# Turned groups in a two-pass pair-interaction kernel: fourteen instead of sixteen, GpSimd's order by due dates, the first layer's weight split at items 40 to 70

## The chip, the cores and the metric

One core of a Trainium2 chip runs the kernel. The metric is the device time of one execution in microseconds; lower is better. The engines are named as in the profile: PE is TensorE (PEld its weight loads), DVE is VectorE, ACT is ScalarE, POOL is GpSimd, SP is SyncE, which here only issues DMAs.

## The reference

A batch of 512 samples has 40 ids each. Every id picks a row of 64 floats from its table. Each of the 780 pairs of rows gives one number through a 64x64 matrix of its own; these numbers and 16 dense values go through three small layers.

```python
e = stack([tbl_f[ids[:, f]] for f in range(40)], axis=1)        # 512 x 40 x 64
z = einsum('bie,fie,bif->bi', e[:, rowidx], param, e[:, colidx])  # 512 x 780
h = concatenate([z, dense_ctx], axis=1)                          # 512 x 796
h = maximum(h @ W_top1 + b_top1, 0)                              # 512 wide
h = maximum(h @ W_top2 + b_top2, 0)                              # 256 wide
y = h @ W_top3
```

## The kernel before

**Passes and couples.** The batch is cut into two halves, and the whole pair work is done once per half (`PASSES`, `PASS_BT` = 2 tiles of 128 samples). Two neighbouring fields form a couple, so a pass has 20 couples and the program 40 (0 to 19 in the first pass, 20 to 39 in the second). POOL gathers a couple with four indirect DMAs (`gather`, L413); PE transposes the rows (L562), and ACT copies them from PSUM to `e_pairs` (L456). That step is "T" in the order; from couple 14 on it takes two couples at once.

**Items.** The pair work is cut into 100 items per pass, M0 to M199 in all. Each is a matmul step of PE into one of three PSUM buffers (`U_SLOTS`) and one multiply of DVE, which reads PSUM. There are four kinds:

- F and X: PE multiplies weights by transposed rows (L580), DVE multiplies the result by transposed rows (L501), and PE sums the products by a selection matrix (L606, step "S").
- B ("turned", batch on the partitions): PE multiplies the transposed rows by weights (L592), DVE multiplies by the gathered rows (L513), and ACT sums each of 16 column blocks by an activation with an accumulator (L468, step "R"). `b_prod` has three buffers.
- G: like B, with DVE's multiply at L519, but POOL sums, by six halving adds over two items at a time (`fold`, L428 and L435). `g_prod` has four buffers, that is two folds; DVE waits for the fold two groups earlier before it writes.

A group (c, m) of eight pairs of fields by couple is done as F or B, or as X in the first pass and G in the second. `G_GROUPS` lists the 16 groups of that last sort. Items are laid out by `items_of_a_pass`, which spreads B and G evenly over a pass.

**Orders.** `schedule` writes one list of steps, and PE, ACT and DVE each walk through it in order, so that an engine that waits at one step holds up all its later ones. "W" is the split of the first layer's weights: ACT rounds 128x1024 of them to `w1_hi` (L461), and DVE subtracts to get `w1_lo` (L535). It is done four times, behind items 4 to 7 (`W1_AT`). The raw weights lie in the space of `g_prod`; SP loads them behind the third weight chunk, after it has waited for couple 2's rows (L386). "C" turns the sums of B and G groups into rows for the first layer (L626).

POOL has an order of its own: couples in order, and a fold ahead of a gather where the fold's second item comes before the item at which the gather's buffer is free, or over 30 items before the item that needs the couple (`GATHER_LEAD`). In the second pass it comes to: gathers up to couple 33, fold 0, couples 34 and 35, folds 1 to 4, couples 36 and 37, folds 5 and 6, couples 38 and 39, folds 7 to 15.

Of the kernel before, what the change touches and what calls it, by code (L numbers as in the profile page):

```python
# [7 lines left out]
P = 128  # L8
# [19 lines left out]
B_GROUPS = [(c, 0) for c in range(7, 19)]  # L30
G_GROUPS = [(4, 0), (5, 0), (6, 0)] + [(c, 4) for c in range(8, 19)] + [(19, 0), (19, 4)]
KEPT, KEPT_LAST = 4, 8
B_RANGES, G_RANGE = [(14, 94), (6, 97)], (3, 91)

# [5 lines left out]
def items_of_a_pass(p):  # L40
    f = []
    for c in range(1, COUPLES):
        turned = [m + x for group, m in B_GROUPS + G_GROUPS if group == c for x in range(4)]
        if p == 0:
            f += [("X", (c, m, x)) for group, m in G_GROUPS if group == c for x in range(2)]
        ms = [m for m in range(c - c % 2) if m not in turned]
        f += [("F", ((c, c, m, m), (c, c, m + 1, m + 1))) for m in ms[::2]]
        if c % 4 == 3:
            f.append(("F", ((c - 2, c - 2, c - 3, c - 3), (c, c, c - 1, c - 1))))
            f.append(("F", ((c - 3, c - 2, c - 3, c - 2), (c - 1, c, c - 1, c))))  # L50


    b = [("B", (c, m, i)) for c, m in B_GROUPS for i in range(PASS_BT)]
    g = [("G", (c, m, i)) for c, m in G_GROUPS for i in range(PASS_BT)] if p else []
    total, items, come, bs, gs = len(f) + len(b) + len(g), [], 0, 0, 0
    for at in range(total):
        if even(at, gs, len(g), *G_RANGE) and g[gs][1][0] <= come + 2:
# [62 lines left out]
Z_WINDOWS = 16  # L120
ZF = -(-NF // Z_WINDOWS)
ZX = ZF
ZA = ZX + 2 * len(G_GROUPS) // Z_WINDOWS
DENSE_COL = 16 * len(B_GROUPS)
FOLDS = 6
ZC = -(-(DENSE_COL + DENSE) // P)
ZB = ZA + ZC
W1_CHUNKS = -(-ZB // 2)
assert 2 * len(G_GROUPS) % Z_WINDOWS == 0


def pair_index(i, j):
# [10 lines left out]
WEIGHT_RING, G_RING, PROD_RING, B_RING, FOLD_RING = 6, 8, 7, 3, 4  # L143
BEHIND, SUM_BEHIND = 3, 2
LEAD = 7
W1_AT = [4, 5, 6, 7]
GATHER_LEAD = 30

GROUPS = [(c,) for c in range(14)] + [(c, c + 1) for c in range(14, PASSES * COUPLES, 2)]
STARVED, EARLY_GROUPS = 9, 12
GROUP_OF = {c: g for g, cs in enumerate(GROUPS) for c in cs}


def item_bank(n):
# [24 lines left out]


def block_ends(n):
    return window(n)[1] == Z_WINDOWS - 1 or kind(n) == "F" and OF["F"].index(n) % NF == NF - 1


def ended(n):
# [45 lines left out]
KEPT_COUPLES = [c for c in range(PASSES * COUPLES) if rows_kept(c)]  # L233


TURNS = [("B", x, [n for n in OF["B"] if B_GROUPS.index(ALL[n][1][:2]) <= 8 * x + 7][-1]) for x in range(ZC)]
TURNS += [("G", x, OF["G"][Z_WINDOWS * (x + 1) - 1]) for x in range(ZA - ZX)]
TURNS.sort(key=lambda x: x[2])


def schedule():

    steps, groups, taken, done, late, turned = [], 0, 0, 0, [], 0
    for n in range(ALL_ITEMS):
        while groups < len(GROUPS) and group_at(min(n + 1, ALL_ITEMS - 1) if STARVED <= groups < EARLY_GROUPS else n) >= groups:  # L250
            if groups < STARVED:
                steps += [("S", x) for x in SUMS[done:taken]]
                done = taken
            steps.append(("T", groups))
            groups += 1
        while late and n > late[0] + SUM_BEHIND:
            steps.append(("R", late.pop(0)))
        steps.append(("M", n))
        if n in W1_AT:
            steps.append(("W", W1_AT.index(n)))  # L260
        taken += kind(n) in "FX"
        if kind(n) == "B":
            late.append(n)
        size = session(done) if done < taken else 1
        if taken - done >= size and n >= SUMS[done + size - 1] + BEHIND:
            steps += [("S", x) for x in SUMS[done:done + size]]
            done += size
            if EARLY_GROUPS <= groups < len(GROUPS) and group_at(min(n + LEAD, ALL_ITEMS - 1)) >= groups:
                steps.append(("T", groups))
                groups += 1  # L270
            elif groups == len(GROUPS) and turned < len(TURNS) and n >= TURNS[turned][2] + 8:
                steps.append(("C", turned))
                turned += 1
    steps += [("R", x) for x in late] + [("S", x) for x in SUMS[done:taken]]
    return steps + [("C", x) for x in range(turned, len(TURNS))]


def build(nc, tables, ids, chunks, w1, ident, sel, dense, b1, w2, b2, w3, out):
# [6 lines left out]
    with ctx:  # L285
# [87 lines left out]
        def _(sp):  # L373
            sp.dma_start(ids_sb[:], ids).then_inc(ids_in, 16)
            sp.dma_start(ident_sb[:], ident).then_inc(ident_in, 16)
            for c in range(ALL_CHUNKS):
                if c >= WEIGHT_RING:
                    sp.wait_ge(u_done, LAST_USE[c - WEIGHT_RING] + 1)
                sp.dma_start(weights[:, c % WEIGHT_RING, :], chunks[c]).then_inc(weights_in[c % WEIGHT_RING], 16)
                if c == 0:  # L380
                    sp.dma_start(sel_sb[:], sel).then_inc(sel_in, 16)
                if c == 2:

                    sp.wait_ge(kept_in[2], 16 * 2 * PASS_BT)
# [15 lines left out]
        @block.gpsimd  # L400
        def _(pool):
            nc.gpsimd.memset(z_cols[:, :, DENSE_COL + DENSE:], 0.0).then_inc(z_zeroed, 1)
            pool.wait_ge(ids_in, 16)

            def gather(n):
# [12 lines left out]
            def fold(g):  # L418
# [13 lines left out]
                x, w = g // (Z_WINDOWS // 2), 4 * (g % (Z_WINDOWS // 2))  # L432
# [5 lines left out]
            g = 0  # L438
            for n in range(PASSES * COUPLES):
                need = min(x for x in range(ALL_ITEMS) if group_at(x) >= GROUP_OF[n])  # L440
                free = STEPS.index(("T", buffer_free(n))) if buffer_free(n) is not None else 0
                while g < len(G_GROUPS) and (STEPS.index(("M", OF["G"][PASS_BT * g + 1])) < free
                                             or OF["G"][PASS_BT * g + 1] + GATHER_LEAD < need):
                    fold(g)
                    g += 1
                gather(n)
            for x in range(g, len(G_GROUPS)):
                fold(x)

        @block.scalar  # L450
        def _(act):
            for what, n in STEPS:
# [8 lines left out]
                    nc.scalar.copy(w1_hi[:, n, :], w1_raw[:, n, :]).then_inc(w1_hi_done, 1)  # L461
                elif what == "R":
                    (c, m, i), b = ALL[n][1], count(n) - 1
                    bt, col = PASS_BT * (n // ITEMS) + i, 16 * B_GROUPS.index((c, m))
                    act.wait_ge(prod_done, n + 1)
                    for x in range(16):
                        part = b_prod[:, b % B_RING, x // 8, x % 8, :]
                        last = nc.scalar.activation(part, part, ACT.Copy, accum_out=z_cols[:, bt, col + x:col + x + 1])  # L468
                    last.then_inc(summed, 1)
                elif what == "C":  # L470
                    act.wait_ge(turned, n + 1)
# [80 lines left out]
        def _(pe):  # L552
# [56 lines left out]
                last.then_inc(reduced, 1)  # L609

            def turn_sums(n):
                which, x, _ = TURNS[n]
                if n == 0:
                    pe.wait_ge(e_done, len(GROUPS))
                    pe.wait_ge(z_zeroed, 1)
                    pe.wait_ge(dense_in, 16)
                else:
                    pe.wait_ge(zc_lo_done, n)
                if which == "B":
                    pe.wait_ge(summed, count(TURNS[n][2]))  # L620
# [126 lines left out]
```

## Time and profile before

| | |
|---|---|
| median of 3 runs | 357.93 us (356.07 to 359.67) |
| the profiled execution | 357.11 us |
| its span, first to last instruction | 355.3 us |
| PE busy | 306.0 us (86%) |
| DVE busy | 247.4 us (70%) |
| ACT busy | 207.2 us (58%) |
| POOL busy | 239.9 us (68%) |

Matmuls overlap and their ends are modelled, so a busy PE is not PE at its peak. The shares are averages over stages with different limits: the start (to about 55 us), the rest of the first pass (to about 175 us), the second pass (to about 324 us) and the three layers.

### The profile page before, as it was taken

Reading aid. Unit: us, or ns where it says so; the run is one execution under the profiler, and the core shown is the slowest. Engines: PE = TensorE matmul, PEld = TensorE weight load, DVE = VectorE, ACT = ScalarE, POOL = GpSimd, SP = SyncE. Lnnn points to the kernel's source line nnn. Section 1 sums busy time; section 2 is a strip of 40 time slices with the busy share of each in tenths; the row PEclk is TensorE's granted clock in tenths of the full one; section 3 lists DMA queues with packets and bytes.
Section 4 is the critical chain, followed back from the end, with each engine's and each line's share of the span. In section 5 each row is a group of like instructions: output and inputs, shape, how many; then the busy total and the mean of one; then the engine's idle time right before and its main releaser. Section 6 shows DMA issues by size and latency. Waiting matters only on the chain.

```text
span 355.3 us, 7659 instructions
## 1 busy us (share of the span) xinstructions
PE 306.0 (86%) x2448; PEld 180.9 (51%) x2448; DVE 247.4 (70%) x231; ACT 207.2 (58%) x1576; POOL 239.9 (68%) x261
## 2 busy tenths in 40 slices
PE   0147678999999999999989969994939999999997
PEld 0024444565665666656745435452524455466874
DVE  0014576779899888998878759985828999996010
ACT  1000400777996997999114957974744878893010
POOL 5777877777777777777505799889799787760000
PEclk9999999999999999999999998997887999999999
DMA  6176222434344344444323231430511431000000
GB/s 209 29 248 245 60 81 87 116 119 147 88 144 145 94 138 144 123 130 132 105 95 122 81 128 62 137 130 7 160 42 60 129 112 59 1 2 3 2 0 0
DMA packets 14999, 34.79 MB, mean 98 GB/s; under 512 B 4720, under 2 KB 5488, under 8 KB 14960
## 3 DMA queue, kind: packets, MB, share of 16 engines
q1 hardware_dynamic: 9840, 29.06, 23.9%
q0 software_dynamic: 5120, 5.25, 6.9%
q8 instruction: 20, 0.33, 0.4%
q14 instruction: 19, 0.16, 0.1%
HBM read 34.29 MB, written 0.00 MB: 97 GB/s over the span
## 4 chain that ended last, share of the span: by engine, by line
PE 53%; POOL 19%; issue 5%; DVE 5%; ACT 3%; DVEq 0%
PE psum L580 21%; POOL g_prod L428 12%; PE psum L592 11%; PE psum L606 11%; POOL gathered L413 6%; ACT b_prod L468 2%; PE psum L562 2%; DVE prod L501 2%; PE psum L667 2%; PE psum L661 2%; PE psum L660 2%; PE psum L659 2%; DVE g_prod L519 1%; DVE b_prod L513 1%; POOL g_cols L435 1%
## 5 line engine op out<-in xcount | busy, mean ns | idle before, releaser
L468 ACT ACTIVATE b_prod<-b_prod 128x64 f32<-128x64 f32 x768 | 183.9, 242 | 32.9 <-DVE b_prod L513 32.7
L501 DVE TENSOR_TENSOR prod<-psum,e_pairs 128x1024 f32<-128x1024 f32 x120 | 142.9, 1217 | 51.6 <-PE psum L580 51.4
L468 ACT ACTIVATION_READ_ACCUMULATOR b_prod<-b_prod 128x1 f32 x768 | 144.8, 189 | 0.0
L580 PE MATMUL psum<-e_pairs,weights 64*128 64x256 f32 x960 | 129.1, 402 | 6.3 <-ACT e_pairs L456 3.4
L413 POOL DMA_INDIRECT gathered<-in_tbl,ids_sb x112 | 108.5, 969 | 33.7 <-issue 32.9
L580 PEld LDWEIGHTS psum<-e_pairs,weights 64*128 64x128 f32 x960 | 93.9, 195 | 50.3 <-issue 38.8
L428 POOL TENSOR_TENSOR g_prod<-g_prod 128x1024 f32<-128x1024 f32 (+4 forms) x80 | 81.9, 1024 | 26.1 <-DVE g_prod L519 21.1
L592 PE MATMUL psum<-weights,e_pairs 64*128 64x512 f32 x320 | 87.1, 641 | 14.2 <-DVE g_prod L519 13.4
L606 PE MATMUL psum<-prod,sel_sb 128*32 128x256 f32 x960 | 63.7, 387 | 6.1 <-DVE prod L501 6.1
L513 DVE TENSOR_TENSOR b_prod<-psum,kept 128x1024 f32<-128x1024 f32 x48 | 58.4, 1216 | 5.5 <-PE psum L592 5.5
L456 ACT COPY e_pairs<-psum 128x256 f32<-128x256 f32 (+1 forms) x27 | 12.8, 472 | 83.2 <-PE psum L562 83.1
L592 PEld LDWEIGHTS psum<-weights,e_pairs 64*128 64x128 f32 x320 | 31.0, 199 | 38.3 <-issue 36.6
L606 PEld LDWEIGHTS psum<-prod,sel_sb 128*32 128x32 f32 x960 | 25.5, 109 | 42.4 <-DVE prod L501 18.1
L519 DVE TENSOR_TENSOR g_prod<-psum,kept_last 128x1024 f32<-128x1024 f32 x24 | 29.3, 1219 | 19.0 <-POOL g_cols L435 16.8
L413 POOL DMA_INDIRECT kept<-in_tbl,ids_sb x32 | 30.3, 948 | 11.4 <-issue 9.5
L562 PE MATMUL psum<-ident_sb,kept 128*128 128x128 f32 x16 | 4.0, 360 | 20.7 <-DMA kept<-in_tbl,ids_sb 20.7
L413 POOL DMA_INDIRECT kept_last<-in_tbl,ids_sb x16 | 15.1, 943 | 4.9 <-issue 4.9
L562 PEld LDWEIGHTS psum<-ident_sb,kept 128*128 128x128 f32 x16 | 2.0, 172 | 23.1 <-issue 23.1
L545 DVE TENSOR_SCALAR e_pairs<-psum,b_sb 128x512 f32<-128x512 f32 x2 | 1.5, 752 | 17.0 <-PE psum L661 17.0
L519 DVE TENSOR_TENSOR g_prod<-psum,kept 128x1024 f32<-128x1024 f32 x8 | 9.7, 1218 | 2.9 <-PE psum L592 2.9
L477 ACT ACTIVATE e_pairs<-psum,b_sb 128x512 f32<-128x512 f32 x2 | 1.4, 688 | 17.1 <-PE psum L661 17.1
L659 PE MATMUL psum<-z_hi,w_hi 128*128 128x512 f32 x28 | 11.0, 392 | 0.0
(35 smaller groups left out, 101.3 us busy)
## 6 DMA issues: line engine op xcount, KB each, us to landing
weights<-in_chunks SPq DMA_DIRECT2D x50, 512.0 KB
g_prod<-in_w SPq DMA_DIRECT2D x4, 512.0 KB, 5.9
gathered<-in_tbl,ids_sb POOLq DMA_INDIRECT x112, 2.4
kept<-in_tbl,ids_sb POOLq DMA_INDIRECT x32, 2.5
e_pairs<-in_w SPq DMA_DIRECT2D x1, 512.0 KB
kept_last<-in_tbl,ids_sb POOLq DMA_INDIRECT x16, 2.5
ids_sb<-in_idx SPq DMA_DIRECT2D x1, 80.0 KB, 1.9
ident_sb<-in_ident SPq DMA_DIRECT2D x1, 64.0 KB, 1.9
```

The source lines that it names most:

```text
L413: pool.indirect_dma_start(out=rows[i][:, EMB * (k % 2):EMB * (k % 2 + 1)], out_offset=None, in_=tables[k], in_offset=bass.IndirectOffsetOn ...
L428: nc.gpsimd.tensor_tensor(part[:, :, 0:size], part[:, :, 0:size], part[:, :, size:2 * size], ALU.add)\
L456: nc.scalar.copy(e_pairs[:, c % COUPLES:c % COUPLES + size, batch_half(c // COUPLES)], psum[:, E_BANK, 0:HALF * size].rearrange("p (c b) - ...
L468: last = nc.scalar.activation(part, part, ACT.Copy, accum_out=z_cols[:, bt, col + x:col + x + 1])
L501: nc.vector.tensor_tensor(prod[:, f % PROD_RING].rearrange("q o j b -> q j o b"), u, e, ALU.mult)\
L513: nc.vector.tensor_tensor(b_prod[:, b % B_RING].rearrange("q o j f -> q o (j f)"), u, e.to_broadcast([P, 2, 4 * P]), ALU.mult).then_inc(pr ...
L519: nc.vector.tensor_tensor(g_prod[:, b % FOLD_RING].rearrange("q d o f -> q o d f"), u.rearrange("q o (d f) -> q o d f", d=2), e, ALU.mult)\
L562: last = nc.tensor.transpose(psum[:, E_BANK, HALF * at + P * i:HALF * at + P * (i + 1)], rows, ident_sb[:])
L580: last = nc.tensor.matmul(psum[:, item_bank(n) + o, HALF * j:HALF * (j + 1)], weights[rows, ring, at + P * j:at + P * (j + 1)], e_pairs[ro ...
L592: last = nc.tensor.matmul(psum[:, item_bank(n) + o, :], e_pairs[rows, c, P * bt:P * (bt + 1)], weights[rows, ring, at:at + 4 * P], start=T ...
L606: last = nc.tensor.matmul(psum[32 * g:32 * g + 32, Z_BANK, z_region(n)], sel_sb[:, 30 - 2 * w:62 - 2 * w], prod[:, f % PROD_RING, g % 2, g ...
L659: nc.tensor.matmul(psum[:, n, :], w_hi, z_hi[:, b, :], start=(b == order[0]), stop=False)
```

## The change

- Groups (19, 0) and (19, 4) are no longer turned: two X items each of the first pass and two G items each of the second become two F items each. A pass still has 100 items. The first pass has 48 F, 28 X and 24 B (before 44, 32, 24), the second 48 F, 26 B and 26 G (before 44, 24, 32).
- Of the 14 groups left, (13, 4) is summed by ACT in the second pass (`X_BY_SCALAR`); POOL folds 13. ACT's sums of that group go to `g_cols`, whose last block POOL zeroes at the start.
- POOL's order comes from `gpsimd_order`, which gives every gather and fold an earliest item and a due item and takes the ready one that is due first. Worked out, it is: gathers up to couple 33, fold 0, couple 34, fold 1, couple 35, folds 2 to 4, couples 36 and 37, folds 5 to 7, couples 38 and 39, folds 8 to 12.
- `W1_AT` is 40, 50, 60, 70, and SP loads the raw weights behind chunk 9 without a wait of its own.

```diff
+X_GROUPS = [(4, 0), (5, 0), (6, 0)] + [(c, 4) for c in range(8, 19)]
+X_BY_SCALAR = [(13, 4)]
+G_GROUPS = [x for x in X_GROUPS if x not in X_BY_SCALAR]
...
-    b = [("B", (c, m, i)) for c, m in B_GROUPS for i in range(PASS_BT)]
+    b = [("B", (c, m, i)) for c, m in (sorted(B_GROUPS + X_BY_SCALAR) if p else B_GROUPS) for i in range(PASS_BT)]
...
-W1_AT = [4, 5, 6, 7]
-GATHER_LEAD = 30
+FIRST_GATHERED, GATHER_AHEAD, GATHER_ITEMS, FOLD_ITEMS = 52, 8, 4.1, 4.8
+W1_AT = [40, 50, 60, 70]
...
+def gpsimd_order(steps):
+    def item_at(step):
+        return max([n for what, n in steps[:steps.index(step)] if what == "M"], default=0)
+    couples, groups = [], []
+    for c in range(PASSES * COUPLES):
+        at = RING_COUPLES.index(c) - G_RING if not rows_kept(c) else -1
+        free = item_at(("T", GROUP_OF[RING_COUPLES[at]])) + 1 if at >= 0 else 0
+        couples.append(("gather", c, free, item_at(("T", GROUP_OF[c])) - GATHER_AHEAD))
+    for g in range(len(G_GROUPS)):
+        items = OF["G"][PASS_BT * g:PASS_BT * g + FOLD_RING + 1]
+        groups.append(("fold", g, items[PASS_BT - 1] + 2, items[-1] - FOLD_ITEMS))
+    order, at = [], 0
+    while couples or groups:
+        heads = [x[0] for x in (couples, groups) if x]
+        ready = [x for x in heads if x[2] <= at]
+        what, x, free, _ = min(ready, key=lambda x: x[3]) if ready else min(heads, key=lambda x: x[2])
+        (couples if what == "gather" else groups).pop(0)
+        order.append((what, x))
+        at = max(at, free) + (GATHER_ITEMS if what == "gather" else FOLD_ITEMS)
+        if what == "gather" and x < COUPLES:
+            at = FIRST_GATHERED
+    return order
...
-                if c == 2:
-                    sp.wait_ge(kept_in[2], 16 * 2 * PASS_BT)
+                if c == 9:
                     for x in range(W1_CHUNKS):
                         sp.dma_start(w1_raw[:, x, :], w1[:, x, :]).then_inc(w1_in[x], 16)
...
+            nc.gpsimd.memset(g_cols[:, ZA - ZX - 1], 0.0).then_inc(z_zeroed, 1)
...
                     act.wait_ge(prod_done, n + 1)
+                    if n == SCALAR_X[0]:
+                        act.wait_ge(z_zeroed, 2)
                     for x in range(16):
                         part = b_prod[:, b % B_RING, x // 8, x % 8, :]
-                        last = nc.scalar.activation(part, part, ACT.Copy, accum_out=z_cols[:, bt, col + x:col + x + 1])
+                        if (c, m) in B_GROUPS:
+                            col = 16 * B_GROUPS.index((c, m)) + x
+                            to = z_cols[:, PASS_BT * (n // ITEMS) + i, col:col + 1]
+                        else:
+                            z, col = x_row(c, m, x // 8, x % 8 // 2, x % 2)
+                            to = g_cols[:, z - ZX, i, col:col + 1]
+                        last = nc.scalar.activation(part, part, ACT.Copy, accum_out=to)
```

The rest adapts the places of sums in the first layer's rows, and what step "C" waits for.

## Rows read from the trace of the kernel before

**Rows 1.** Busy time by stretch; columns: stretch, length, engines with instructions, granted clock, DMA.

```profile
20.00:28.00 8.00, 3.38 (x17) 1.75 (x18) 1.22 (x1) 0.35 (x1) 5.87 (x7) 1.00 0.94 335
...
90.00:140.00 50.00, 49.65 (x482) 31.24 (x482) 45.37 (x45) 44.53 (x363) 37.80 (x41) 1.00 0.41 122
...
189.00:266.00 77.00, 63.40 (x448) 33.42 (x445) 55.53 (x50) 53.52 (x421) 66.26 (x73) 0.92 0.29 93
266.00:324.00 58.00, 57.03 (x436) 29.89 (x436) 55.46 (x52) 44.51 (x356) 41.94 (x48) 0.95 0.17 56
```

**Rows 2.** The chain that ended last, from 186 to 266 us, by line.

```profile
by line: POOL g_prod L428 51.4%; POOL gathered L413 28.4%; issue 13.4%; DVE g_prod L519 3.1%; POOL g_cols L435 2.4%; PE psum L580 1.4%; ACT e_pairs L456 0.7%; DVEq L507 0.1%; DVE prod L501 0.1%; DVEq L512 0.1%; DVEq L517 0.1%
```

**Rows 3.** Waits of the whole run; columns: us in total, times, longest.

```profile
DVE g_prod L519 <- POOL g_cols L435: 16.8, 3, 6.9
```

**Rows 4.** Timeline of DVE, second pass; columns: start, length, instruction, idle before.

```profile
189.56 1.22 DVE L513 TENSOR_TENSOR b_prod<-psum,kept 128x1024 f32<-128x1024 f32 x1
...
211.23 1.23 DVE L519 TENSOR_TENSOR g_prod<-psum,kept_last 128x1024 f32<-128x1024 f32 x1 [4.34 <-POOL g_cols L435]
...
265.21 1.23 DVE L519 TENSOR_TENSOR g_prod<-psum,kept_last 128x1024 f32<-128x1024 f32 x1 [6.94 <-POOL g_cols L435]
...
322.91 1.23 DVE L501 TENSOR_TENSOR prod<-psum,e_pairs 128x1024 f32<-128x1024 f32 x1 [0.25 <-PE psum L580]
```

**Rows 5.** Timeline of POOL, second pass.

```profile
189.72 5.44 POOL L428 TENSOR_TENSOR g_prod<-g_prod 128x1024 f32<-128x1024 f32 x5 [14.46 <-DVE g_prod L519]
...
195.64 0.96 POOL L413 DMA_INDIRECT gathered<-in_tbl,ids_sb  x1
...
205.34 5.44 POOL L428 TENSOR_TENSOR g_prod<-g_prod 128x1024 f32<-128x1024 f32 x5
...
211.05 5.42 POOL L428 TENSOR_TENSOR g_prod<-g_prod 128x1024 f32<-128x1024 f32 x5
```

**Rows 6.** Timeline of PE: transposes of couples 3, 4, 5, and of 14 with 15.

```profile
27.78 0.66 PE L562 MATMUL psum<-ident_sb,kept 128*128 128x128 f32 x2 [2.71 <-DMA kept<-in_tbl,ids_sb]
...
35.69 0.44 PE L562 MATMUL psum<-ident_sb,gathered 128*128 128x128 f32 x2
...
41.92 0.44 PE L562 MATMUL psum<-ident_sb,gathered 128*128 128x128 f32 x2
...
92.21 0.66 PE L562 MATMUL psum<-ident_sb,gathered 128*128 128x128 f32 x4
```

**Rows 7.** Timeline of POOL: gathers of couples 3, 7 and 15.

```profile
21.77 0.94 POOL L413 DMA_INDIRECT kept<-in_tbl,ids_sb  x1 [0.30 <-issue]
...
39.23 1.75 POOL L413 DMA_INDIRECT gathered<-in_tbl,ids_sb  x1 [0.30 <-issue]
...
84.41 0.94 POOL L413 DMA_INDIRECT gathered<-in_tbl,ids_sb  x1 [0.30 <-issue]
```

**Rows 8.** DMA issues of the page; columns: count, median us from issue to landing.

```profile
kept<-in_tbl,ids_sb POOLq DMA_INDIRECT x32, 2.5
```

**Rows 9.** Groups by form: the weight split; columns: busy us, mean ns, idle before.

```profile
L535 DVE TENSOR_TENSOR w_lo<-g_prod,w_hi 128x1024 fp32r<-128x1024 f32 x4 | 4.9, 1214 | 0.0
...
L461 ACT CAST w_hi<-g_prod 128x1024 fp32r<-128x1024 f32 x4 | 4.0, 1047 | 0.0
```

**Rows 10.** Timeline of ACT, then of DVE, about item 40.

```profile
97.22 0.25 ACT L468 ACTIVATE b_prod<-b_prod 128x64 f32<-128x64 f32 x1
...
96.44 2.35 DVE L501 TENSOR_TENSOR prod<-psum,e_pairs 128x1024 f32<-128x1024 f32 x2
```

**Rows 11.** Pieces of the chain; columns: start, length, what.

```profile
93.49 7.66 ACT b_prod L468 x64
...
163.53 0.86 PE psum L580 x8
164.40 1.43 PE psum L606 x24
```

**Rows 12.** Groups of ACT from 189 to 324 us.

```profile
L468 ACT ACTIVATE b_prod<-b_prod 128x64 f32<-128x64 f32 x384 | 92.0, 242 | 31.7 <-DVE b_prod L513 31.7
```

More of the change, by code:

```diff
@@ L30 @@
 B_GROUPS = [(c, 0) for c in range(7, 19)]
-G_GROUPS = [(4, 0), (5, 0), (6, 0)] + [(c, 4) for c in range(8, 19)] + [(19, 0), (19, 4)]
+X_GROUPS = [(4, 0), (5, 0), (6, 0)] + [(c, 4) for c in range(8, 19)]
+X_BY_SCALAR = [(13, 4)]
+G_GROUPS = [x for x in X_GROUPS if x not in X_BY_SCALAR]
 KEPT, KEPT_LAST = 4, 8
@@ L42, in items_of_a_pass @@
     for c in range(1, COUPLES):
-        turned = [m + x for group, m in B_GROUPS + G_GROUPS if group == c for x in range(4)]
+        turned = [m + x for group, m in B_GROUPS + X_GROUPS if group == c for x in range(4)]
         if p == 0:
-            f += [("X", (c, m, x)) for group, m in G_GROUPS if group == c for x in range(2)]
+            f += [("X", (c, m, x)) for group, m in X_GROUPS if group == c for x in range(2)]
         ms = [m for m in range(c - c % 2) if m not in turned]
@@ L122 @@
 ZX = ZF
-ZA = ZX + 2 * len(G_GROUPS) // Z_WINDOWS
+X_BLOCK = Z_WINDOWS // 2
+ZA = ZX - -len(X_GROUPS) // X_BLOCK
 DENSE_COL = 16 * len(B_GROUPS)
@@ L128 @@
 W1_CHUNKS = -(-ZB // 2)
-assert 2 * len(G_GROUPS) % Z_WINDOWS == 0
 def pair_index(i, j):
@@ L153, with x_row @@
 GROUP_OF = {c: g for g, cs in enumerate(GROUPS) for c in cs}
+def x_row(c, m, o, j, half):
+    w = 2 * X_GROUPS.index((c, m)) + j % 2
+    return ZX + w // Z_WINDOWS, z_row(w % Z_WINDOWS, j // 2, o, half)
 def item_bank(n):
@@ L183, in block_ends @@
 def block_ends(n):
-    return window(n)[1] == Z_WINDOWS - 1 or kind(n) == "F" and OF["F"].index(n) % NF == NF - 1
+    return window(n)[1] == Z_WINDOWS - 1 or n == OF["X"][-1] or kind(n) == "F" and OF["F"].index(n) % NF == NF - 1
 def ended(n):
@@ L233 @@
 KEPT_COUPLES = [c for c in range(PASSES * COUPLES) if rows_kept(c)]
-TURNS = [("B", x, [n for n in OF["B"] if B_GROUPS.index(ALL[n][1][:2]) <= 8 * x + 7][-1]) for x in range(ZC)]
-TURNS += [("G", x, OF["G"][Z_WINDOWS * (x + 1) - 1]) for x in range(ZA - ZX)]
-TURNS.sort(key=lambda x: x[2])
+TURNS = [("B", x, [n for n in OF["B"] if ALL[n][1][:2] in B_GROUPS[8 * x:8 * x + 8]]) for x in range(ZC)]
+TURNS += [("G", x, [n for n in OF["B"] + OF["G"] if ALL[n][1][:2] in X_GROUPS[X_BLOCK * x:X_BLOCK * (x + 1)]])
+          for x in range(ZA - ZX)]
+TURNS.sort(key=lambda x: max(x[2]))
 def schedule():
@@ L270, in schedule @@
                 groups += 1
-            elif groups == len(GROUPS) and turned < len(TURNS) and n >= TURNS[turned][2] + 8:
+            elif groups == len(GROUPS) and turned < len(TURNS) and n >= max(TURNS[turned][2]) + 8:
                 steps.append(("C", turned))
@@ L336, in build @@
         block = ctx.enter_context(nc.Block())
+        SCALAR_X = [n for n in OF["B"] if ALL[n][1][:2] in X_GROUPS]
         def z_region(n):
@@ L430, in fold @@
                 pool.wait_ge(folded, FOLDS * g + FOLDS - 1)
-                x, w = g // (Z_WINDOWS // 2), 4 * (g % (Z_WINDOWS // 2))
+                at_x = X_GROUPS.index(G_GROUPS[g])
+                x, w = at_x // X_BLOCK, 4 * (at_x % X_BLOCK)
                 to = g_cols[:, x].rearrange("q i (d o r) -> q (i d) o r", d=2, o=2)[:, :, :, w:w + 4]
@@ L435, in fold @@
                 nc.gpsimd.tensor_tensor(to, pair[:, :, :, :, 0], pair[:, :, :, :, 1], ALU.add).then_inc(folded, 1)
[L438 to L448, printed above, removed]
+            for what, x in gpsimd_order(STEPS):
+                if what == "gather":
+                    gather(x)
+                else:
+                    fold(x)
         @block.scalar
@@ L463, in _ @@
                     (c, m, i), b = ALL[n][1], count(n) - 1
-                    bt, col = PASS_BT * (n // ITEMS) + i, 16 * B_GROUPS.index((c, m))
                     act.wait_ge(prod_done, n + 1)
+                    if n == SCALAR_X[0]:
+                        act.wait_ge(z_zeroed, 2)
                     for x in range(16):
                         part = b_prod[:, b % B_RING, x // 8, x % 8, :]
-                        last = nc.scalar.activation(part, part, ACT.Copy, accum_out=z_cols[:, bt, col + x:col + x + 1])
+                        if (c, m) in B_GROUPS:
+                            col = 16 * B_GROUPS.index((c, m)) + x
+                            to = z_cols[:, PASS_BT * (n // ITEMS) + i, col:col + 1]
+                        else:
+                            z, col = x_row(c, m, x // 8, x % 8 // 2, x % 2)
+                            to = g_cols[:, z - ZX, i, col:col + 1]
+                        last = nc.scalar.activation(part, part, ACT.Copy, accum_out=to)
                     last.then_inc(summed, 1)
@@ L611, in turn_sums @@
             def turn_sums(n):
-                which, x, _ = TURNS[n]
+                which, x, sources = TURNS[n]
                 if n == 0:
                     pe.wait_ge(e_done, len(GROUPS))
-                    pe.wait_ge(z_zeroed, 1)
+                    pe.wait_ge(z_zeroed, 2)
                     pe.wait_ge(dense_in, 16)
@@ L618, in turn_sums @@
                     pe.wait_ge(zc_lo_done, n)
+                for k, done, size in (("B", summed, 1), ("G", folded, FOLDS / PASS_BT)):
+                    items = [x for x in sources if kind(x) == k]
+                    if items:
+                        pe.wait_ge(done, int(size * count(max(items))))
                 if which == "B":
-                    pe.wait_ge(summed, count(TURNS[n][2]))
                     parts = [z_cols[:, bt, P * x:P * (x + 1)] for bt in range(BT)]
                 else:
-                    pe.wait_ge(folded, FOLDS * (x + 1) * Z_WINDOWS // 2)
                     parts = [g_cols[:, x, i, :] for i in range(PASS_BT)]
@@ L711 @@
                 for j in range(4):
-                    if what == "B":
+                    if (c, m) in B_GROUPS:
                         row = ZA * P + 16 * B_GROUPS.index((c, m)) + 8 * o + 2 * j
@@ L715 @@
                     else:
-                        w = 2 * G_GROUPS.index((c, m)) + j % 2
-                        z = ZX + w // Z_WINDOWS
-                        z_rows = [P * z + z_row(w % Z_WINDOWS, j // 2, o, h) for h in range(2)]
+                        z_rows = [P * z + row for z, row in (x_row(c, m, o, j, h) for h in range(2))]
                     put(at + j, 2 * c + o, m + j, z_rows)
```

## The prediction

> **What bounds the kernel now.** I read the table of busy time by stretch first. From 90 to 140 us PE is busy 49.65 of 50 us, DVE 45.37 and ACT 44.53: three engines run close together. From 189 to 266 us PE has 63.4 of 77 us, DVE 55.5, and POOL 66.3, the highest [rows 1]; from 266 to 324 us DVE has 55.5 of 58. So the second pass has a POOL stage and then a DVE stage. The chain of waits says the same: from 186 to 266 us the folds (L428) are 51.4% of it and POOL's gathers 28.4% [rows 2]. The table of waits shows how POOL's lateness reaches the rest: DVE's G multiply waited three times, 16.8 us in all, for the fold two groups earlier [rows 3]. On DVE's timeline these stand before 211.23 and 265.21 us, and once between [rows 4]; PE has three PSUM buffers, so it stands still soon after.
>
> POOL's timeline gives the prices [rows 5]. A fold costs 211.05 - 205.34 = 5.7 us. Two couples, eight gathers, cost 205.34 - 195.64 = 9.7 us. Sixteen folds and six couples are 16 x 5.7 + 3 x 9.7 = 120 us. DVE goes from item 107 at 189.56 to item 199 at 322.91 us [rows 4]: 133.35 us for 92 items, of which 16.8 are the three waits. The rest is 116.6 us, 1.267 us an item.
>
> The start is a chain of its own. PE's transposes of couple 3 wait for its rows until 27.78 us [rows 6], though the last of its gathers is issued at 21.77 us [rows 7] and a gather lands 2.5 us after issue in the median [rows 8]: 24.3 us. From 20 to 28 us DMA is 94% busy at 335 GB/s [rows 1]; this is where the raw weights of the first layer come in. I count the difference, 27.8 - 24.3 = 3.5 us, as theirs.
>
> **The change, part by part.** *Start.* The load leaves this place, so couple 3 can be turned 3.5 us sooner. The splits behind items 4 and 6 leave DVE: each stands between the two products that PE needs before the next transposes, which is part of the 41.92 - 35.69 = 6.2 us from one couple to the next [rows 6]. A split is 1.21 us on DVE [rows 9]; back to back I count 1.1 for the first, and 0.9 for the second, which partly lies beside slow matmuls. The splits behind items 5 and 7 lie beside the next transposes and cost nothing. Sum: -3.5 - 1.1 - 0.9 = -5.5 us. Bounds: 0, if something else holds couple 3, and -7.
>
> The gain must survive up to the transposes of couples 14 and 15, at 92.21 us [rows 6], which 5.5 us sooner is 86.7. Couple 15's last gather is issued at 84.41 us [rows 7] and lands at 86.9: 0.2 us late. But three gathers of before took about 1.75 to 1.95 us instead of 0.94, beginning 39.23 us [rows 7] (one of them), each beside a subtraction of the split. Without these the gathers come 3 x 0.9 = 2.7 us sooner and the margin is 2.5 us. By the Trainium skill (SBUF — State Buffer, "SBUF: two separate sides") VectorE with two SBUF inputs and GpSimd exclude each other from a shared pair of ports for a whole instruction; that agrees with the stretched gather, and four such locks of 1.21 us would, as an estimate, give back up to 4.9 us.
>
> *The split at items 40 to 70.* It brings 4 x 1.21 = 4.9 us of DVE and 4 x 1.05 = 4.2 us of ACT [rows 9] into a stretch where DVE idles 4.6 of 50 us and ACT 5.5 [rows 1]. The cover is this idle time and PE's three buffers; if it is gone, all 4.9 us count. Between 0 and 4.9 I take half, +2.5: DVE's idle time is just as large as what comes in, and not in the right places. The raw weights themselves are loaded some 30 items ahead; their 2 MB meet gathers of couples 10 to 12, which have some 3 us to spare. I put that at nothing, at most 3.5 us as in the start.
>
> *POOL in the second pass.* Thirteen folds and six couples are 13 x 5.7 + 3 x 9.7 = 103 us, and the G items run from item 103 to 188. From item 107 to 188 are 81 items x 1.267 = 103 us: just balanced, where before 120 us met some 109 (items 103 to 189). I lay out the new order from the end of item 107 at DVE's undisturbed pace. Fold 0 ends at 5.7 us, couple 34 at 10.6, fold 1 at 16.3, couple 35 at 21.1, folds 2 and 3 at 32.5. Fold 4 must wait for item 134 (27 x 1.267 = 34.2) and ends at 39.9; couples 36 and 37 end at 49.6, folds 5, 6, 7 at 55.3, 61.0 and 66.7, couples 38 and 39 at 76.4, fold 8 at 82.1. Now the customers, each item's multiply starting (items past 107) x 1.267 - 1.2. Item 151 needs fold 5: 54.5, late by 0.8 us. Couples 38 and 39 are needed before item 169, at 77.3; they land at about 77.7, late by 0.4. Item 171 needs fold 8: 79.9, late by 2.2. Other customers are in time. Delays of a chain do not add in full, so I leave 3 us of the 16.8; bounds 1 and 9. POOL will idle again before fold 0, as for 14.46 us before [rows 5], since the new order also puts that fold ahead of couple 34; those gathers would have had room there.
>
> *Four F for four G and two B for two G (second pass).* DVE's count is unchanged. PE gains four sums; a sum is 1.43 / 3 = 0.48 us [rows 11], 1.9 us in all, and I take +1, since DVE is the fuller engine in the last stage [rows 1]; bounds 0 and 1.9. In the first pass F and X together stay 76. ACT gets two more sums of 7.66 / 2 = 3.83 us [rows 11]. From 189 to 324 us it idles 31.7 us for DVE's products [rows 12], which covers 7.7 us: nothing; all 7.7 if the sums lag and `b_prod` fills. POOL's zeroing at the start lies beside the load of the indices, the last step C and the three layers are as before: nothing.
>
> *Sum.* Second pass from item 107: 92 x 1.267 + 1 + 3 = 120.6 us instead of 133.35, so -12.8. In all -5.5 + 2.5 - 12.8 = -15.8 us, span 355.3 - 15.8 = 339.5 us. Outside the span the profiled execution has 1.8 us, which gives 341.3 us; that execution (357.11) lies 0.8 us under the median of the runs (357.93), so I state 341.5 us.
>
> **The rivals.** *A: the split waits behind ACT's sums (the slower side).* ACT rounds before DVE subtracts, and in ACT's order the rounding stands behind a sum. At item 40 ACT begins its next sum at 97.22 us and DVE ends that item at 98.8 [rows 10]: the rounding, 1.05 us, would be done at 98.3, with 0.5 us to spare. If ACT is one sum late at each of the four places, DVE waits 3.83 - 0.5 = 3.3 us each and PE behind it: 4 x 3.3 = 13 us, 354.7 us, no change that counts. That is the point from which it decides; two sums late is 4 x 7.2 = 29 us, 370 us. For it: ACT's 44.5 of 50 us [rows 1]. Against: the margin read off is there without backlog. *B: POOL stays the bound.* The due dates assume 4.1 items per gathered couple and 4.8 per fold; if gathers wait behind folds that wait for their items, 10 us of the 16.8 stay: 348.5 us. For it speaks that my layout has no slack. *C: the start gives its gain back*, because gathers bound it up to couple 15, or because the later load of 2 MB holds them up: 341.5 + 5.5 = 347 us. *D: more.* The granted clock is 0.92 from 189 to 266 us and 0.95 to 324 [rows 1]: 2 x (0.08 x 77 + 0.05 x 58) = 18 us at the lower of two levels, 1.2 instead of 2.4 GHz, in which PE did half. Were all of this on the path it would be 9 us; much of it is idle time that I have counted, so I take 6: 335.5 us. The Trainium skill (TensorE: Matmul & The Clock Gate, Part 1) has idle time as what brings the lower level; the trace agrees, as the full stretch from 90 to 140 us shows 1.00.
>
> **How the numbers follow.** My forecast of 341.5 us has 50%, B 17%, C 15%, D 10%, A 8%. The range goes from 334 (D with a little more) to 350 (B and C); outside lie A and B with C together. A measurement of this kernel can tell about 1% from no change, 3.6 us, so faster means under 354.3. Forecast, B, C and D are all faster; of A I give half to no change and half to slower, and 4% of the rest to B and C together with more cost of the split: faster 0.88, same 0.07, slower 0.05.
>
> **What would show it.** Right: couple 3 transposed at about 24.3 us; item 40 some 5.5 us sooner than before; DVE's wait for folds 1 to 6 us instead of 16.8; POOL's last fold done before item 196; a granted clock near 1.00 in the second pass. Wrong: a wait of DVE for ACT's rounding of over 1 us at items 40 to 70 (A); DVE waiting 9 us or more for folds (B); PE waiting for gathered rows between couples 8 and 15 (C); ACT without idle time in the second pass, its sums holding DVE.

## The result and the profile after

The changed kernel takes 340.81 us (median of 4 runs, 340.71 to 342.86); the kernel before, beside it, 357.74. The ratio is 0.954, 95% interval 0.948 to 0.960. The profiled execution took 340.81 us with a span of 339.0, against 355.3 before: 16.3 us less.

Busy time by stretch of the changed kernel (stretch, length, PE, PEld, DVE, ACT and POOL, granted clock, DMA), as in [rows 1]:

```profile
20.00:28.00 8.00, 5.58 (x27) 3.20 (x28) 1.23 (x1) 0.74 (x2) 6.00 (x7) 1.00 0.11 25
90.00:140.00 50.00, 49.35 (x478) 29.95 (x474) 48.54 (x46) 47.22 (x362) 38.19 (x39) 1.00 0.43 132
187.00:264.00 77.00, 74.28 (x574) 38.83 (x574) 70.99 (x64) 68.43 (x549) 65.07 (x72) 1.00 0.36 115
264.00:308.00 44.00, 41.32 (x342) 23.35 (x346) 37.99 (x37) 36.54 (x292) 27.34 (x31) 0.96 0.10 35
```

In 77 us of the second pass DVE now has 71 us instead of 55.5, ACT 68.4 instead of 53.5, and POOL about as much as before. The granted clock stands at 1.00 where it was 0.92. DMA is 11% busy from 20 to 28 us, where it was 94%, and in the middle of the first pass the split has filled DVE from 45.4 to 48.5 us.

The waits of the changed kernel (us in total, times, longest) answer to [rows 3]:

```profile
PE psum L603 <- DMA gathered<-in_tbl,ids_sb: 5.3, 3, 3.4
...
DVE g_prod L560 <- POOL g_cols L476: 0.8, 1, 0.8
```

DVE waits for folds once, 0.8 us, instead of 16.8. A wait that was not among the long ones takes its place: PE waits 5.3 us for gathered rows, in three waits. The two long ones are seen at the end of the timeline of PE (transposes are L603); its first lines are the start, which [rows 6] has for the kernel before:

```profile
25.16 0.69 PE L603 MATMUL psum<-ident_sb,kept 128*128 128x128 f32 x2
26.31 5.49 PE L621 MATMUL psum<-e_pairs,weights 64*128 64x256 f32 x24 [0.46 <-ACT e_pairs L490]
...
33.70 0.44 PE L603 MATMUL psum<-ident_sb,gathered 128*128 128x128 f32 x2
...
38.80 0.44 PE L603 MATMUL psum<-ident_sb,gathered 128*128 128x128 f32 x2
...
43.86 0.44 PE L603 MATMUL psum<-ident_sb,gathered 128*128 128x128 f32 x2
...
239.80 0.44 PE L603 MATMUL psum<-ident_sb,gathered 128*128 128x128 f32 x2 [1.59 <-DMA gathered<-in_tbl,ids_sb]
...
266.62 0.44 PE L603 MATMUL psum<-ident_sb,gathered 128*128 128x128 f32 x2 [3.36 <-DMA gathered<-in_tbl,ids_sb]
```

The two late transposes are couples 37 and 39. DVE's timeline (items 107, 150, 151, 169 and 199; compare [rows 4]) shows what they cost it, 2.40 and 4.64 us, beside the 0.78 us for fold 5:

```profile
185.93 1.21 DVE L560 TENSOR_TENSOR g_prod<-psum,kept 128x1024 f32<-128x1024 f32 x1
...
241.35 1.22 DVE L542 TENSOR_TENSOR prod<-psum,e_pairs 128x1024 f32<-128x1024 f32 x1 [2.40 <-PE psum L621]
243.35 1.23 DVE L560 TENSOR_TENSOR g_prod<-psum,kept_last 128x1024 f32<-128x1024 f32 x1 [0.78 <-POOL g_cols L476]
...
268.65 1.22 DVE L554 TENSOR_TENSOR b_prod<-psum,kept 128x1024 f32<-128x1024 f32 x1 [4.64 <-PE psum L633]
...
306.61 1.22 DVE L542 TENSOR_TENSOR prod<-psum,e_pairs 128x1024 f32<-128x1024 f32 x1 [0.25 <-PE psum L621]
```

POOL's timeline: folds 0 and 4, the last gathers of couples 37 and 39, and fold 8; compare [rows 5].

```profile
187.23 5.44 POOL L468 TENSOR_TENSOR g_prod<-g_prod 128x1024 f32<-128x1024 f32 x5 [12.49 <-DVE g_prod L560]
...
221.85 5.47 POOL L468 TENSOR_TENSOR g_prod<-g_prod 128x1024 f32<-128x1024 f32 x5 [1.82 <-DVE g_prod L560]
...
236.54 0.94 POOL L453 DMA_INDIRECT gathered<-in_tbl,ids_sb  x1 [0.30 <-issue]
...
263.57 0.94 POOL L453 DMA_INDIRECT gathered<-in_tbl,ids_sb  x1 [0.30 <-issue]
264.52 5.42 POOL L468 TENSOR_TENSOR g_prod<-g_prod 128x1024 f32<-128x1024 f32 x5
```

POOL still idles 12.49 us before fold 0, and then its gathers of couples 36 and 37 stand behind fold 4, which waits 1.82 us for its items, and those of 38 and 39 behind fold 7.

DVE's 200 multiplies, set against those of before, give the account: item 8 is 5.2 us earlier, item 36 4.8, item 72 3.6, item 107 3.6, item 199 16.3. So 5.2 us come at the start, 1.6 are lost up to item 72 (0.4 of them before item 36), and 12.7 come in the second pass.

### The profile page after: what moved, and what is told of

Same layout as the page of the kernel before. It is cut to its first block, busy times and chain, and to the rows that moved or that the text cites. A ratio compares the mean times of both kernels' runs of the same rounds, so it can differ in the third digit from the quotient of the medians.

```text
span 339.0 us, 7793 instructions
## 1 busy us (share of the span) xinstructions
PE 302.7 (89%) x2496; PEld 179.9 (53%) x2496; DVE 246.2 (73%) x230; ACT 214.2 (63%) x1640; POOL 223.7 (66%) x244
## 4 chain that ended last, share of the span: by engine, by line
PE 55%; POOL 25%; issue 8%; DVE 5%; DMA 3%; ACT 3%; DVEq 0%
PE psum L621 21%; POOL gathered L453 14%; PE psum L633 12%; PE psum L647 11%; POOL g_prod L468 6%; POOL kept L453 5%; DMA gathered<-in_tbl,ids_sb 3%; DVE prod L542 3%; PE psum L603 2%; ACT b_prod L509 2%; PE psum L710 2%; PE psum L704 2%; PE psum L703 2%; PE psum L702 2%; DVE b_prod L554 1%
## 5 line engine op out<-in xcount | busy, mean ns | idle before, releaser
L509 ACT ACTIVATE b_prod<-b_prod 128x64 f32<-128x64 f32 x800 | 191.5, 243 | 4.0 <-DVE b_prod L554 3.9
L542 DVE TENSOR_TENSOR prod<-psum,e_pairs 128x1024 f32<-128x1024 f32 x124 | 147.6, 1216 | 53.8 <-PE psum L621 53.8
L509 ACT ACTIVATION_READ_ACCUMULATOR b_prod<-b_prod 128x1 f32 x800 | 151.3, 189 | 0.0
L621 PE MATMUL psum<-e_pairs,weights 64*128 64x256 f32 x992 | 131.8, 397 | 5.2 <-ACT e_pairs L490 2.6
L468 POOL TENSOR_TENSOR g_prod<-g_prod 128x1024 f32<-128x1024 f32 (+4 forms) x65 | 66.7, 1027 | 25.2 <-DVE g_prod L560 21.0
L633 PE MATMUL psum<-weights,e_pairs 64*128 64x512 f32 x304 | 79.5, 614 | 1.4 <-issue 0.7
L633 PEld LDWEIGHTS psum<-weights,e_pairs 64*128 64x128 f32 x304 | 27.4, 188 | 21.3 <-issue 19.6
L560 DVE TENSOR_TENSOR g_prod<-psum,kept_last 128x1024 f32<-128x1024 f32 x20 | 24.3, 1216 | 0.8 <-POOL g_cols L476 0.8
L603 PE MATMUL psum<-ident_sb,kept 128*128 128x128 f32 x16 | 4.0, 362 | 18.1 <-DMA kept<-in_tbl,ids_sb 18.1
L603 PE MATMUL psum<-ident_sb,gathered 128*128 128x128 f32 x56 | 10.7, 293 | 5.3 <-DMA gathered<-in_tbl,ids_sb 5.3
L603 PEld LDWEIGHTS psum<-ident_sb,gathered 128*128 128x128 f32 x56 | 5.7, 141 | 13.9 <-issue 8.4
L603 PEld LDWEIGHTS psum<-ident_sb,kept 128*128 128x128 f32 x16 | 2.0, 172 | 20.5 <-issue 20.5
```

The costliest lines, as they stand in the source:

```text
L468: nc.gpsimd.tensor_tensor(part[:, :, 0:size], part[:, :, 0:size], part[:, :, size:2 * size], ALU.add)\
L542: nc.vector.tensor_tensor(prod[:, f % PROD_RING].rearrange("q o j b -> q j o b"), u, e, ALU.mult)\
L560: nc.vector.tensor_tensor(g_prod[:, b % FOLD_RING].rearrange("q d o f -> q o d f"), u.rearrange("q o (d f) -> q o d f", d=2), e, ALU.mult)\
L603: last = nc.tensor.transpose(psum[:, E_BANK, HALF * at + P * i:HALF * at + P * (i + 1)], rows, ident_sb[:])
L621: last = nc.tensor.matmul(psum[:, item_bank(n) + o, HALF * j:HALF * (j + 1)], weights[rows, ring, at + P * j:at + P * (j + 1)], e_pairs[ro ...
L633: last = nc.tensor.matmul(psum[:, item_bank(n) + o, :], e_pairs[rows, c, P * bt:P * (bt + 1)], weights[rows, ring, at:at + 4 * P], start=T ...
```

## The experiments

My theory after the result: the start's gain is the load and two splits; the middle costs 1.6 us; the second pass gains because POOL has fewer folds, and what still waits there is due to where the gathers stand in POOL's order. The rivals: the order by due dates is what brought the gain; the start's gain is given back in a pass that POOL bounds; the amount of POOL's work still sets the end. All ten kernels were timed in 3 rounds beside the kernel before (357.4 to 358.3 us there).

**The split put back.**

```diff
-W1_AT = [40, 50, 60, 70]
+W1_AT = [4, 5, 6, 7]
-                if c == 9:
+                if c == 2:
+                    sp.wait_ge(kept_in[2], 16 * 2 * PASS_BT)
```

> The changed kernel with one part undone: the split of the first layer's weights stands behind items 4 to 7 again, and its load behind the third weight chunk with the wait for couple 2. My theory: the move is worth what DVE's item times show, 5.2 us at item 8 less 1.6 us lost by item 72, so 3.6 us in the end: 344.4 us, with DVE's items of the second pass some 3 to 4 us later than in the changed kernel. Rival (the gain of the start is given back later, since POOL bounds the second pass anyway): 340.8 us as in the changed kernel.

346.59 us (344.62 to 347.08), ratio 0.965 (0.961 to 0.969): 5.8 us slower than the changed kernel in the median, 3.9 from fastest to fastest. The move keeps its gain to the end, and the rival falls. The profiled execution lost more than expected, because matmuls at the start ran slowly for longer. PE's timeline shows the 24 matmuls of items 8 to 10, which take 2.86 us in the changed kernel, and the busy time from 50 to 56 us has a granted clock of 0.55, near the lower of the two levels:

```profile
50.59 5.23 PE L622 MATMUL psum<-e_pairs,weights 64*128 64x256 f32 x24 [0.51 <-issue]
```

```profile
50.00:56.00 6.00, 5.49 (x32) 4.37 (x34) 2.60 (x3) 0.37 (x1) 4.48 (x6) 0.55 0.10 22
```

**Only the load put back.** The second half of that diff alone.

> The changed kernel with the load of the first layer's weights put back behind the third weight chunk and behind the wait for couple 2, the split left at items 40 to 70. My theory: the load holds up the rows of couple 3, whose transposes go from 25.2 us to about 27.8 us; item 4 is 2.0 us later and so is the end, 342.8 us. The other 3.2 us of the start belong to the splits that stood between two transposes and stay gained. Rival (the load is harmless, the splits were all of it): couple 3 at 25.2 us and 340.8 us.

342.96 us (342.24 to 343.43), 2.15 us more than the changed kernel where 2.0 was expected. PE's timeline has couple 3:

```profile
28.39 0.66 PE L604 MATMUL psum<-ident_sb,kept 128*128 128x128 f32 x2 [3.42 <-DMA kept<-in_tbl,ids_sb]
```

The load holds up these rows: the transposes come 3.2 us later than in the changed kernel. Item 8, at 48.2 us, is only 2.2 later, since the 24 matmuls of items 1 to 3 happened to be faster here (5.49 us in the changed kernel):

```profile
29.51 4.20 PE L622 MATMUL psum<-e_pairs,weights 64*128 64x256 f32 x24 [0.46 <-ACT e_pairs L491]
```

So the 2.15 us at the end are less than the load's part, and agree with the expectation partly by luck: by the last section these matmuls vary without an edit. Item 8 is 3.0 us earlier than in the kernel before; that is about the splits' part.

**POOL's old rule with the new groups.**

```diff
-            for what, x in gpsimd_order(STEPS):
-                if what == "gather":
-                    gather(x)
-                else:
-                    fold(x)
+            g = 0
+            for n in range(PASSES * COUPLES):
...
+                while g < len(G_GROUPS) and (STEPS.index(("M", OF["G"][PASS_BT * g + 1])) < free
+                                             or OF["G"][PASS_BT * g + 1] + GATHER_LEAD < need):
+                    fold(g)
+                    g += 1
+                gather(n)
```

> The changed kernel with POOL's order worked out by the rule of before (fold first only where its second item precedes the item that frees the gather's buffer, or lies over 30 items ahead of the need). For these 13 groups it comes to couples 34 and 35, folds 0 to 2, couples 36 and 37, folds 3 to 5, couples 38 and 39, folds 6 to 12. My theory: fewer folds are what helps, and the due dates are not, because this order uses the 12.5 us in which POOL idles before fold 0; PE's two waits for gathered rows (2.4 and 4.6 us on DVE) go, and waits of DVE for folds of about 3 us come: 337 us. Rival (the order by due dates is what removes the waits): waits for folds of 8 us or more come back, 346 us or more.

339.88 us (339.0 to 340.16), ratio 0.948 (0.945 to 0.950): no slower than with the due dates, so these do not bring the gain. Less came than I expected, though (337 us). DVE's waits for folds came to 4.6 us instead of about 3, as the list of waits shows. And PE waited for couple 11 in the first pass, while the 2 MB of raw weights came in; this is on PE's timeline, and the busy time from 65 to 70 us has all DMA engines at work:

```profile
DVE g_prod L567 <- POOL g_cols L477: 4.6, 2, 2.6
```

```profile
68.98 0.41 PE L610 MATMUL psum<-ident_sb,gathered 128*128 128x128 f32 x2 [1.54 <-DMA gathered<-in_tbl,ids_sb]
```

```profile
65.00:70.00 5.00, 3.46 (x26) 2.19 (x24) 3.49 (x3) 1.64 (x14) 3.78 (x5) 1.00 1.02 395
```

This run had been 6.4 us ahead of the kernel before at item 20 and was 5.1 ahead at item 24.

**The due dates fitted to the trace.** In the changed kernel's trace couple 19 is gathered at item 48, a couple takes 3.8 items and a fold 4.7.

```diff
-FIRST_GATHERED, GATHER_AHEAD, GATHER_ITEMS, FOLD_ITEMS = 52, 8, 4.1, 4.8
+FIRST_GATHERED, GATHER_AHEAD, GATHER_ITEMS, FOLD_ITEMS = 48, 8, 3.8, 4.7
```

> The changed kernel with the three figures of the due-date planner fitted to the trace: first couples gathered at item 48 instead of 52, 3.8 items for a couple instead of 4.1, 4.7 items for a fold instead of 4.8. The order becomes couples 34 to 36, folds 0 and 1, couple 37, folds 2 and 3, couple 38, folds 4 and 5, couple 39, folds 6 to 12. My theory: POOL's idle time before fold 0 takes three couples, no later item or transposition waits for POOL, and of the 7.8 us that DVE lost to POOL (0.8 to a fold, 2.4 and 4.6 to late rows) some 6 go: 334.5 us. Rival (DVE's own pace bounds the second pass, and what it loses at one place it makes good at another): 340 us.

334.3 us (333.89 to 334.96), ratio 0.933 (0.930 to 0.935): 6.5 us under the changed kernel, as laid out, and the rival (340) falls. POOL's timeline shows couple 36, the third to be gathered ahead of fold 0, start at 186.53 us as soon as its buffer is free, and fold 0 at 191.33:

```profile
186.53 0.94 POOL L453 DMA_INDIRECT gathered<-in_tbl,ids_sb  x1 [2.48 <-PE psum L603]
...
191.33 5.46 POOL L468 TENSOR_TENSOR g_prod<-g_prod 128x1024 f32<-128x1024 f32 x5
```

Its list of waits has no wait of DVE for a fold and none of PE for gathered rows. In 77 us from 187 DVE is busy 73.5:

```profile
187.00:264.00 77.00, 76.61 (x598) 40.90 (x596) 73.50 (x66) 71.36 (x576) 65.98 (x72) 1.00 0.35 118
```

DVE goes from item 107 (185.28 us) to item 199 (299.68) in 114.4 us: 1.243 us an item. This is the pace of the second pass without waits for POOL.

**The change's order alone, with 16 groups.** The kernel before with `gpsimd_order` and the change's figures in place of its rule.

> The kernel before with one part of the change alone: POOL's order by the due dates as the change has them, with all 16 groups and the split as before. For these it comes to folds 0 and 1, couple 34, fold 2, couple 35, folds 3 to 6, couples 36 and 37, folds 7 to 9, couples 38 and 39, folds 10 to 15. My theory: the amount of POOL's work bounds this stage, not its order; laid out with 5.7 us a fold, 4.85 us a couple and 1.22 us an item, DVE still waits some 17 us for folds: 355 us, about the kernel before. Rival (the order by due dates removes the waits): 345 us or less.

357.36 us (355.46 to 360.52), ratio 1.000 (0.996 to 1.004). DVE's waits for folds are about those of before (16.8 us in three):

```profile
DVE g_prod L542 <- POOL g_cols L464: 17.8, 4, 6.7
```

**The split's move alone.** The kernel before with the split at items 40 to 70 and the load behind chunk 9.

> The kernel before with the other part alone: the split at items 40 to 70, its load behind chunk 9. My theory: 5.2 us gained at the start, 1.6 lost in the middle, and the stage that POOL bounds starts with the first fold's items, so it moves along: 354.2 us. Rival (POOL, not the items, holds the second pass, so the end stays): 357.9 us.

353.31 us (352.22 to 355.32), ratio 0.989 (0.984 to 0.994): 4.1 us gained, near the 3.7 that were expected. In the profiled execution item 199 is 3.7 us earlier than before, with DVE's waits for folds whole:

```profile
DVE g_prod L517 <- POOL g_cols L433: 18.0, 3, 8.2
```

Put beside the changed kernel with the split put back (358.3 - 346.6 = 11.7 us under the kernel before), the two parts are 11.7 + 4.1 = 15.8 us of the 16.9.

**All 14 groups folded by POOL.**

```diff
-X_BY_SCALAR = [(13, 4)]
+X_BY_SCALAR = []
```

> The changed kernel with all 14 groups folded by POOL, none summed by ACT in the second pass. ACT has 7.7 us less, POOL one fold of 5.7 us more. My theory: laid out as before, DVE waits some 6 us for fold 5 and under 1 us later, and the waits for late rows of couples 36 to 39 go, so about what the changed kernel loses to POOL (7.8 us): 341 us, no difference that counts. Rival (POOL's amount of work sets the end here too): 5.7 us more, 346.5 us.

344.17 us (343.93 to 344.74), ratio 0.963 (0.960 to 0.965): 3.4 us slower than the changed kernel, between theory and rival. My layout had 6 to 7 us of waits; the list of waits has 11.7:

```profile
DVE g_prod L560 <- POOL g_cols L476: 11.7, 3, 5.6
```

**Fitted dates, and the split before the second pass.** The fitted figures, and

```diff
-W1_AT = [40, 50, 60, 70]
+W1_AT = [93, 96, 98, 100]
-                if c == 9:
+                if c == 14:
```

> The changed kernel with the planner's figures fitted to the trace (48, 3.8 and 4.7 items), and in addition the split at items 93, 96, 98 and 100, where DVE waits for the transposes of the second pass, with its load behind chunk 14, when the gathers of the first pass are done. My theory: the split's loss in the middle (1.2 to 1.6 us) goes for the most part and the start keeps all of its gain: 333 us against 334.3 us with the fitted figures alone. Rival (the split delays the transposes of the second pass, where ACT and DVE stand in a chain): 335.5 us or more.

333.41 us (332.77 to 333.63), ratio 0.932 (0.929 to 0.935), some 0.9 us under the fitted dates alone. That difference is not shown to be the split's: the kernel before, beside it, was 0.85 us faster too than beside the fitted dates, and the ratios are 0.932 and 0.933. By DVE's items it is 1.1 us ahead of that kernel at item 76, but only 0.2 at item 100 and 0.3 at the end: the split loses in its new place most of what it lost in the old, where I had expected 1.3 us of gain.

**Sixteen groups with fitted dates.** The kernel before with `gpsimd_order` and 48, 3.8, 4.7.

> The kernel before, with its 16 groups and its split, but POOL's order by due dates with the figures fitted to the trace (48, 3.8 and 4.7 items): couples 34 and 35, fold 0, couple 36, folds 1 to 5, couple 37, folds 6 to 9, couples 38 and 39, folds 10 to 15. It tells the amount of POOL's work from the time at which POOL begins it. My theory: what counts is that the couples go into the idle time before fold 0; laid out at 1.24 us an item, DVE still waits some 2.3 and 5.2 us for folds instead of 17 to 18: 346 us. Rival (16 folds are too many whatever the order): 352 us or more.

348.53 us (348.29 to 348.87), ratio 0.974 (0.970 to 0.978): 9 us gained without one fold less, between theory and rival. The waits left are somewhat longer than laid out (2.3 and 5.2 us), and rows are late once:

```profile
DVE g_prod L542 <- POOL g_cols L464: 9.9, 2, 7.8
...
PE psum L585 <- DMA gathered<-in_tbl,ids_sb: 3.1, 1, 3.1
```

**Fourteen groups on POOL with fitted dates.**

> The changed kernel with all 14 groups folded by POOL and the order by the fitted due dates: couples 34 to 36, folds 0 to 2, couple 37, folds 3 and 4, couple 38, folds 5 to 7, couple 39, folds 8 to 13. My theory: no item waits over 0.5 us for POOL, so giving (13, 4) to ACT is worth nothing once POOL starts in time: 334.3 us as with the fitted figures and 13 folds. Rival (the fourteenth fold still costs what it cost with the change's own figures, 3.4 us): 337.7 us.

333.61 us (333.35 to 334.3), ratio 0.933 (0.929 to 0.937): what the kernel with 13 folds takes, within the spread of both. The fourteenth fold cost 3.4 us only as long as POOL began late. DVE still waits for folds twice, up to 0.8 us where I had expected at most 0.5:

```profile
DVE g_prod L560 <- POOL g_cols L476: 1.3, 2, 0.8
```

The two fastest versions, 333.4 and 333.6 us, lie 7 us under the changed kernel; the runs do not tell them apart.

## Why the prediction came near, and where its terms were off

- **The start: -5.5 stated, -5.2 measured, made up otherwise.** Couple 3 came 2.6 us sooner, not 3.5. Its rows were there; PE, in order, was still summing item 0's products until 25.16 us. The matmuls of items 1 to 3 then took 5.49 us, 0.9 more than before, so couple 4 was 2.0 us sooner. The split behind item 4 gave 1.1 as stated (from couple 4 to couple 5 it is 38.80 - 33.70 = 5.1 us instead of 6.2). The one behind item 6 gave 2.1 instead of 0.9, since from couple 5 to 6 the slow matmuls of before did not come: 43.86 - 38.80 = 5.1 us again. Item 40 came 4.8 us sooner, not 5.5. That -5.2 lies so near to -5.5 is in part luck: in the seven kernels with load and split out of the start, item 8 begins at 44.75 to 45.98 us, that is 5.2 to 6.4 us ahead of the kernel before, and the changed kernel is the slowest of them. The load's part rests on putting it back alone: couple 3 was 3.2 us later, near the 3.5 that I counted.
- **The margin up to couple 15** held but for 0.4 us: PE waited once there for gathered rows, those of couple 12.

```profile
72.78 0.41 PE L603 MATMUL psum<-ident_sb,gathered 128*128 128x128 f32 x2 [0.39 <-DMA gathered<-in_tbl,ids_sb]
```

  The gathers of the start, such as the one at 39.36 us, take 0.94 us now, and four others are stretched in the subtractions' new places, where couples have time to spare. POOL's timeline shows the first of these beside the subtraction at 93.92 us:

```profile
39.36 0.94 POOL L453 DMA_INDIRECT gathered<-in_tbl,ids_sb  x1 [0.30 <-issue]
...
94.28 1.68 POOL L453 DMA_INDIRECT gathered<-in_tbl,ids_sb  x1 [0.30 <-issue]
```

  The other three take 1.34 to 1.43 us. By the Trainium skill (SBUF — State Buffer, "Who interferes with whom") a VectorE instruction with both inputs in SBUF contends with a GpSimd instruction that reads SBUF; these rows agree, with 0.4 to 0.7 us a gather instead of a whole 1.21. Rival C, by its own sign, thus showed, but small. Besides couple 12's 0.4 us here, PE waited 0.7 to 1.5 us for couple 11 in four other runs with the load behind chunk 9 (14 groups on POOL, 14 with fitted dates, the split's move alone, the old rule), longest in the one that was furthest ahead. The fitted dates, with the same load, had no such wait, nor had the run with the load behind chunk 14. That it is the load that holds these rows up is likely from the DMA share, but no run isolates it.
- **The split in the middle: +2.5 stated, +1.2 measured** (item 36 to item 72). The 0.4 us lost just before are the wait for couple 12's rows; the load's cost had been put at nothing. Rival A did not occur: the list of waits has none of a subtraction for its rounding. ACT's and DVE's timelines at item 40 show the rounding done at 93.48 us and the subtraction at 93.92, as DVE got to it, so the margin was 0.4 us as read off:

```profile
92.44 1.04 ACT L495 CAST w_hi<-g_prod 128x1024 fp32r<-128x1024 f32 x1
...
93.92 1.21 DVE L576 TENSOR_TENSOR w_lo<-g_prod,w_hi 128x1024 fp32r<-128x1024 f32 x1
```

- **The second pass: 120.6 us stated from item 107 to 199, 120.7 measured, out of two errors that cancel.** The mis-sized terms are "92 x 1.267 + 1" and "I leave 3 us". The pace without waits for POOL is 1.243 us an item (the kernel with fitted dates), which makes 114.4 us instead of 117.6. I had taken it from the kernel before with its three waits subtracted, but some of the loss beside these waits stayed in it: the granted clock was 0.92 there and 1.00 without them, which would be rival D's effect, in part; how much of it is the clock no run separates. And 6.3 us of lateness were left instead of 3. Fold 5 was late by 0.8 us, as laid out. But fold 8 held nobody, since PE waited first for the rows of couples 37 and 39. So DVE's wait for folds, 0.8 us, fell short of the 1 to 6 that I had named, and "other customers are in time" failed: DVE waited 2.40 us at item 150, for couple 37, and 4.64 at item 169, for couple 39, where 0.4 had been laid out. POOL kept the layout: fold 4 began 34.6 us after fold 0 (34.2 laid out) and the last gather ended at 77.3 (76.4). The items were ahead of it, so the transposes came for rows that had yet to land. The layout also took rows as ready for DVE once landed; from couple 39's transposes (266.62 us) to item 169 (268.65) it is another 2.0 us. With the gathers moved ahead of fold 0 these waits went, and 6.5 us with them.
- **POOL's order before fold 0.** I had seen that POOL would idle there and that gathers would have room, and put no price on it. It had one: the remaining lateness comes from those idle 12.5 us. The due dates as set gain nothing (1.000 with 16 groups; the old rule is no slower with 13); fewer folds do, and with dates that fit the trace both 16 and 14 groups gain. Rival B's reason, planner figures that don't fit, was thus right; its 10 us were too many.
- **Two more sums for ACT, four more for PE** showed no wait of their own. My reason for taking half of PE's 1.9 us was misread: by [rows 1] PE is busy 57.03 of the last 58 us and DVE 55.46, so DVE is not the fuller engine there. No run separates what the four sums cost. ACT's cover is nearly used up. Before its sums ACT waited 31.7 us for DVE's products [rows 12]; among ACT's groups of the changed kernel from 187 to 308 us this is 2.8 us. Of that stretch ACT is busy 68.4 + 36.5 = 105 of 121 us, and the rest it mostly waits for transposes.

```profile
L509 ACT ACTIVATE b_prod<-b_prod 128x64 f32<-128x64 f32 x416 | 99.6, 242 | 2.8 <-DVE b_prod L554 2.8
```

## What to carry to other kernels

An in-order engine that idles just before a stage it will bound is the first thing to move work into: 12.5 us of idle time filled with gathers gave 6.5 us, and made a fold taken away from the engine (3.4 us) worthless. A planner's figures are to be read off the trace of the kernel they plan for, since being one or two couples out put the same work in the wrong order. And a pace read from a stretch with waits carries more of the waits than the waits' own length.

## What was not expected of the hardware

The same 24 matmuls of items 1 to 3 take 4.62 us in the kernel before and 5.49 in the changed kernel (26.31 us), though the granted clock of both stretches reads 1.00; the same number takes 2.86 us at 44.81. The load beside them is not what decides: with it they take 4.20 to 5.49 us in the profiled executions, without it 4.17 to 5.49. Nor is it what the program does up to there. The run with POOL's old rule differs from the changed kernel only in POOL's order in the second pass, and has them in 4.17 us, again at a clock of 1.00:

```profile
26.14 4.17 PE L628 MATMUL psum<-e_pairs,weights 64*128 64x256 f32 x24 [0.46 <-ACT e_pairs L497]
```

In the run with the split put back a slow stretch came once more at 50.59 us, there with a clock of 0.55. The start of one kernel thus differs by more than 1 us from execution to execution, which is as much as some of the terms above; the cause stays open.
